# A fused cross-attention and gated feed-forward block: new instruction orders for all engines

**Trace summary.** One profiled execution on the slowest core, in us unless ns is written; L12 is line 12 of the kernel. 1 busy time (PEld: TensorE's weight loads), 2 busy tenths in 40 slices (PEclk: granted clock), 3 DMA queues, 4 the chain that ended last, 5 costly groups with the idle time before them and its releaser, 6 DMA issues.

```text
span 139.7 us, 3761 instructions
## 1 busy us (share of the span) xinstructions
PE 129.5 (93%) x1276; PEld 98.0 (70%) x1276; DVE 103.4 (74%) x273; ACT 90.7 (65%) x204; POOL 100.3 (72%) x179
## 2 busy tenths in 40 slices
PE   7974998987999999999999999999999999999990
PEld 2324664564566897689779985997667988988870
DVE  4949799977678469787888849878546996676622
ACT  3314599799488877875964889674992556851610
POOL 7463995999999798787788492554697999761530
PEclk9999599999999999999999999999999999999999
DMA  4579990499968930030199106000041062020222
GB/s 139 164 223 359 388 304 9 88 199 195 144 121 155 127 75 0 5 75 5 38 207 195 21 0 150 5 0 0 0 42 38 5 153 77 2 77 2 75 82 89
DMA packets 32033, 14.08 MB, mean 101 GB/s; under 512 B 25588, under 2 KB 31240, under 8 KB 32008
## 3 DMA queue, kind: packets, MB, share of 16 engines
q1 hardware_dynamic: 31968, 13.77, 42.9%
q10 hardware_dynamic: 40, 0.01, 0.1%
HBM read 5.52 MB, written 2.10 MB: 55 GB/s over the span
## 4 chain that ended last, share of the span: by engine, by line
PE 71%; POOL 9%; DMA 7%; DVE 6%; issue 2%; SPq 2%; ACT 0%; POOLq 0%; ACTq 0%; DVEq 0%
PE ps L1426 31%; PE ps L1452 15%; PE ps L1352 4%; DMA x_sb<-in_x_dram 4%; PE ps L1358 4%; PE ps L1328 3%; PE ps L1330 3%; PE ps L1372 3%; PE ps L1283 3%; DMA n_t<-norm 2%; DVE max_cols L1076 2%; POOL rstd L635 2%; POOL q_parts L664 2%; DVE stats L936 2%; PE ps L1212 2%
## 5 line engine op out<-in xcount | busy, mean ns | idle before, releaser
L1426 PE MATMUL ps<-n_t,w_gu_t 128*128 128x256 f16 x384 | 47.7, 273 | 0.5 <-DMA n_t<-norm 0.5
L1426 PEld LDWEIGHTS ps<-n_t,w_gu_t 128*128 128x128 f16 x384 | 36.6, 98 | 6.7 <-DVE h L1131 1.6
L681 POOL TENSOR_TENSOR h<-h 128x256 f16<-128x256 f32 x48 | 31.5, 674 | 11.2 <-ACT h L843 11.2
L1120 DVE SCALAR_TENSOR_TENSOR gated<-tanh_h,ps 128x256 f32<-128x256 f32 x48 | 20.0, 416 | 13.7 <-ACT tanh_h L834 13.5
L834 ACT ACTIVATE tanh_h<-ps 128x256 f32<-128x256 f32 x48 | 18.4, 384 | 15.2 <-PE ps L1426 15.1
L1452 PE MATMUL ps<-w_d_t,h 128*128 128x256 f16 x192 | 24.9, 273 | 0.0
L786 ACT ACTIVATE probs<-ps,exp_bias 128x512 f32<-128x512 f32 x32 | 21.6, 689 | 4.5 <-PE ps L1330 4.1
L1076 DVE TENSOR_REDUCE max_cols<-ps 128x4 f16<-128x512 f32 x32 | 20.7, 683 | 3.8 <-PE ps L1283 3.0
L1131 DVE SCALAR_TENSOR_TENSOR h<-ps,gated 128x256 f32<-128x256 f32 x48 | 20.4, 424 | 2.0 <-DVE gated L1120 0.4
L843 ACT ACTIVATE h<-h 128x256 f16<-128x256 f32 x48 | 18.6, 412 | 2.6 <-DVE h L1131 2.3
L1452 PEld LDWEIGHTS ps<-w_d_t,h 128*128 128x128 f16 x192 | 18.3, 98 | 2.8 <-issue 0.8
(11 more groups left out here) (100 smaller groups left out, 187.3 us busy)
## 6 DMA issues: line engine op xcount, KB each, us to landing
x_sb<-in_x_dram SPq DMA_DIRECT2D x8, 256.0 KB, 8.8
out_dram<-x_sb SPq DMA_DIRECT2D x8, 256.0 KB, 2.3
kv<-in_ctx_dram SPq DMA_DIRECT2D x4, 256.0 KB, 6.5
w_raw<-in_L_ffn_w_gate_dram SPq DMA_DIRECT2D x1, 768.0 KB, 7.8
w_raw<-in_L_ffn_w_up_dram SPq DMA_DIRECT2D x1, 768.0 KB, 9.4
w_raw<-in_L_ffn_w_down_dram SPq DMA_DIRECT2D x1, 768.0 KB, 8.1
q_stacks<-q_parts SPq DMA_TRANSPOSE x12, 3.4
n_t<-norm SPq DMA_TRANSPOSE x7, 3.1
```

The source lines that it names most:

```text
L681: pool.tensor_tensor(h16[:, r % 2, m, 1, :], h32[:, n % NHB, :], h16[:, r % 2, m, 0, :], ALU.subtract).then_inc(h_low, 1)
L1120: mine(dve.scalar_tensor_tensor(out=gated[:, n % 2, :], in0=tanh_h[:, n % 2, :], scalar=1.0, in1=got[:, 0:SH], op0=ALU.add, op1=ALU.mult))
L1426: ins = pe.matmul(dst, lhs, rhs, start=(w == 0 and (k, l) == terms[0]), stop=(k, l) == terms[-1], skip_group_check=True)
```

**Starting point.**

| what | value |
|---|---|
| measured, median of three | 141.36 us |
| span of the profiled execution | 139.7 us |
| TensorE busy | 129.5 us (93%), 1276 instructions |
| VectorE busy | 103.4 us (74%) |
| GpSimd busy | 100.3 us (72%) |
| ScalarE busy | 90.7 us (65%) |
| share of TensorE in the chain that ended last | 71% |
| TensorE busy from 40 to 120 us | 79.5 us of 80 |

**Task.**

```python
def attention(memory, query, seq_mask, b):        # 4 x 512 x 512, 4 x 512 x 256, 8 heads of 32
    Q = split_heads(query, 8) * 32 ** -0.5
    K, V = split_heads(memory[..., :256], 8), split_heads(memory[..., 256:], 8)
    logits = einsum('bhqd,bhkd->bhqk', Q, K) + b[0] - 1e30 * (1 - mask)
    return merge_heads(softmax(logits) @ V)

def ffn(x, w_gate, w_up, w_down):                 # integer weights / 127, hidden 768
    return (silu(x @ wg.T) * (x @ wu.T)) @ wd.T

x = x + tanh(g_xattn[0]) * attention(ctx_2048, layernorm(x), mask_BxS2_ik0, b)
x = x + tanh(g_ffn[0]) * ffn(layernorm(x), w_gate, w_up, w_down)
```

**Change tried.** All five lists are new. In TensorE's list eight groups of constant products (25 in all) become two (2 and 4), and the row maxima of halves 4 and 5, all scores of half 3 and two steps of those of half 4 now stand ahead of the first gate products `hi0.0` (halves are counted from 0). The other engines' lists follow this order. VectorE computes the query copy `du0` after `sa2` as before, but without `na1` between them. SyncE issues the loads of rows 2 and 3 ahead of the gates and the gate and up weights, and its list begins with the transpose of the gate weights. The tanh of the gates becomes a step `tg` that stands later in ScalarE's list. (Long lists are cut here.)

```diff
@@ -55,7 +55,7 @@
 W_LIMIT = 2047.0
 H_SHRINK = 1.0 / 8.0
 SQUARES = 512
-WARM_UP = (4, 3, 3, 3, 3, 3, 3, 3)
+WARM_UP = (2, 4)
 FIRST_WARM_UP = 14
 K_LIMIT = 7500.0
 SHUT_OUT = -42496.0
@@ -142,52 +142,55 @@
          "la": "low1", "lb": "low2", "du": "dup", "kp": "k_parts", "kr": "k_rest", "ks": "k_stack", "qs": "q_stack",
          "qn": "q_turn", "rm": "row_max", "mx": "max_t", "sc": "scores", "wo": "weigh_o", "wd": "weigh_d",
          "oc": "o_copy", "at": "attn_t", "nt": "n_t", "nn": "n_turn", "hi": "hidden", "pr": "product",
-         "hs": "h_split", "do": "down", "fi": "finish", "jp": "jump"}
+         "hs": "h_split", "do": "down", "fi": "finish", "jp": "jump", "tg": "gate_tanh"}
 
 
 ORDER = {
     "sp": """
-        qn2 wn0 qn3 wn1 wn2 nn0 qn4 qn5 nn1 nn2 qn6 fi0 nn3 qn7 nn4 fi1 nn5 nn6 fi2 fi3 fi4 fi5 fi6 fi7""",
+        wn0 qn2 qn3 qn4 qn5 wn1 nn0 wn2 nn1 qn6 fi0 nn2 qn7 fi1 nn3 fi2 nn4 nn5 fi3 nn6 fi4 fi5 fi6 fi7""",
     "pe": """
-        wu1 mt ft wu2 wu5 qs0.0 ks0 qs0.1 wu0 qs1.0 rm0.0 rm0.1 rm0.2 rm0.3 wu4 rm1.0 rm1.1 mx0 qs1.1 wu7 sc0.0 sc0.1
-        sc0.2 sc0.3 wo0.0 rm1.2 rm1.3 wo0.1 wd0.0 wd0.1 mx1 ks1.0 ks1.1 sc1.0 at0.0 at0.1 sc1.1 sc1.2 rm2.0 rm2.1 wo1.0
-        sc1.3 rm2.2 wu3 rm2.3 rm3.0 rm3.1 wo1.1 wd1.0 wd1.1 mx2 wu6 sc2.0 rm3.2 at1.0 sc2.1 rm3.3 at1.1 sc2.2 sc2.3
-        wo2.0 mx3 ks2.0 hi0.0 hi0.1 wo2.1 wd2.0 wd2.1 hi0.2 hi0.3 sc3.0 sc3.1 hi0.4 at2.0 hi0.5 at2.1 sc3.2 do0.0 hi1.0
-        hi1.1 wo3.0 sc3.3 ks2.1 hi1.2 rm4.0 rm4.1 hi1.3 wo3.1 wd3.0 wd3.1 hi1.4 rm4.2 do0.1 at3.0 hi1.5 rm4.3 do0.2
-        ks3.0 do0.3 mx4 do0.4 do0.5 sc4.0 at3.1 hi2.0 sc4.1 hi2.1 sc4.2 sc4.3 wo4.0 hi2.2 rm5.0 rm5.1 hi2.3 rm5.2 wo4.1
-        wd4.0 wd4.1 hi2.4 rm5.3 do1.0 do1.1 do1.2 at4.0 at4.1 hi2.5 mx5 hi3.0 ks3.1 sc5.0 hi3.1 sc5.1 do1.3 hi3.2 sc5.2
-        rm6.0 rm6.1 hi3.3 do1.4 do1.5 sc5.3 hi3.4 wo5.0 hi3.5 wo5.1 wd5.0 wd5.1 rm6.2 rm6.3 hi4.0 hi4.1 do2.0 do2.1
 ...
+        mt ks0 qs0.0 qs0.1 wu0 rm0.0 rm0.1 rm0.2 rm0.3 wu1 mx0 qs1.0 qs1.1 sc0.0 sc0.1 ft rm1.0 rm1.1 rm1.2
+        rm1.3 sc0.2 wo0.0 sc0.3 ks1.0 ks1.1 mx1 wo0.1 wd0.0 sc1.0 wd0.1 sc1.1 rm2.0 ks2.0 rm2.1 rm2.2 sc1.2
+        sc1.3 rm2.3 wo1.0 at0.0 at0.1 mx2 rm3.0 wo1.1 wd1.0 sc2.0 rm3.1 sc2.1 rm3.2 wd1.1 sc2.2 sc2.3 rm3.3
+        wo2.0 ks2.1 at1.0 rm4.0 mx3 wo2.1 rm4.1 wd2.0 sc3.0 rm4.2 wd2.1 rm4.3 sc3.1 sc3.2 at1.1 mx4 at2.0 rm5.0
+        sc3.3 wo3.0 rm5.1 sc4.0 rm5.2 ks3.0 wo3.1 sc4.1 wd3.0 rm5.3 hi0.0 wd3.1 hi0.1 mx5 sc4.2 at2.1 ks3.1
+        hi0.2 sc4.3 wo4.0 hi0.3 at3.0 sc5.0 do0.0 hi0.4 sc5.1 hi0.5 wo4.1 wd4.0 at3.1 hi1.0 hi1.1 do0.1 rm6.0
+        do0.2 hi1.2 do0.3 rm6.1 do0.4 do0.5 hi1.3 wd4.1 do1.0 rm6.2 hi1.4 at4.0 sc5.2 hi1.5 do1.1 do1.2 rm6.3
+        hi2.0 wo5.0 do1.3 mx6 sc5.3 hi2.1 hi2.2 do1.4 do1.5 hi2.3 wo5.1 at4.1 sc6.0 hi2.4 wd5.0 sc6.1 do2.0
+        rm7.0 rm7.1 do2.1 wd5.1 hi2.5 do2.2 hi3.0 rm7.2 sc6.2 rm7.3 hi3.1 at5.0 hi3.2 do2.3 wo6.0 mx7 do2.4
 ...
     "dve": """
-        sa0 fr kp0 sa1 na0 mc kr0 sa2 na1 du0 br mt ft du1 ks0 kp1 sa3 rm0.0 rm0.1 rm0.2 rm0.3 rm1.0 eb sa4 sa5 kp2
-        rm1.1 du2 sa6 rm1.2 rm1.3 sa7 ks1.0 du3 at0.0 at0.1 rm2.0 sb0 kp3 rm2.1 rm2.2 rm2.3 du4 rm3.0 rm3.1 rm3.2 at1.0
-        rm3.3 at1.1 sb1 du5 pr0.0 pr0.1 pr0.2 pr0.3 pr0.4 pr0.5 at2.0 at2.1 pr1.0 pr1.1 sb2 rm4.0 rm4.1 pr1.2 pr1.3
-        rm4.2 at3.0 rm4.3 pr1.4 pr1.5 ys at3.1 fi0 sb3 pr2.0 du6 pr2.1 rm5.0 pr2.2 pr2.3 rm5.1 du7 rm5.2 rm5.3 pr2.4
-        at4.0 at4.1 pr2.5 pr3.0 sb4 pr3.1 pr3.2 pr3.3 fi1 rm6.0 rm6.1 pr3.4 pr3.5 rm6.2 rm6.3 pr4.0 pr4.1 ck at5.0 pr4.2
 ...
+        sa0 br kp0 kr0 na0 sa1 kp1 mc sa2 du0 mt ks0 na1 rm0.0 rm0.1 du1 rm0.2 rm0.3 sa3 fr eb ft du2 rm1.0
+        rm1.1 rm1.2 rm1.3 kp2 sa4 du3 ks1.0 sa5 rm2.0 rm2.1 rm2.2 rm2.3 at0.0 du4 at0.1 rm3.0 kp3 rm3.1 rm3.2
+        sb0 rm3.3 du5 at1.0 rm4.0 rm4.1 rm4.2 rm4.3 sa6 at1.1 at2.0 rm5.0 rm5.1 sb1 rm5.2 rm5.3 sa7 pr0.0 pr0.1
+        at2.1 pr0.2 at3.0 pr0.3 du6 sb2 ys pr0.4 pr0.5 at3.1 pr1.0 pr1.1 rm6.0 pr1.2 fi0 sb3 rm6.1 pr1.3 rm6.2
+        pr1.4 at4.0 rm6.3 pr1.5 du7 pr2.0 pr2.1 fi1 pr2.2 at4.1 pr2.3 pr2.4 rm7.0 sb4 rm7.1 pr2.5 rm7.2 pr3.0
 ...
     "act": """
-        ha0 ha1 qs0.0 qs0.1 qs1.0 wc0 ha2 wc1 mx0 qs1.1 sc0.0 sc0.1 sc0.2 ha3 sc0.3 oc0.0 ha4 wc2 mx1 oc0.1 sc1.0 ks1.1
-        sq0 sc1.1 sq1 sc1.2 sc1.3 oc1.0 sq2 ha5 hb0 mx2 oc1.1 sc2.0 ha6 sc2.1 sq3 oc2.0 mx3 sc2.2 sc2.3 hi0.0 ks2.0
-        hi0.1 ha7 hb1 hi0.2 hs0.0 hs0.1 hi0.3 oc2.1 sc3.0 hs0.2 hi0.4 hi0.5 sc3.1 hs0.3 hs0.4 hs0.5 hi1.0 hi1.1 sc3.2
-        ks2.1 sc3.3 hs1.0 oc3.0 hi1.2 hs1.1 hi1.3 sq4 hb2 hs1.2 oc3.1 sq5 hi1.4 hs1.3 hi1.5 ks3.0 mx4 sc4.0 hi2.0 sc4.1
-        sq6 sc4.2 hi2.1 hs1.4 sc4.3 hs1.5 oc4.0 hi2.2 hb3 hs2.0 hi2.3 oc4.1 hs2.1 hs2.2 hs2.3 hi2.4 hs2.4 hi2.5 mx5
 ...
+        ha0 qs0.0 ha1 qs0.1 ha2 wc0 mx0 qs1.0 qs1.1 sc0.0 sc0.1 ha3 sc0.2 oc0.0 sc0.3 ks1.1 mx1 tg sc1.0 oc0.1
+        sc1.1 ks2.0 ha4 sc1.2 sc1.3 oc1.0 mx2 ha5 sc2.0 sc2.1 oc1.1 sc2.2 sc2.3 oc2.0 ks2.1 mx3 wc1 sc3.0 hb0
+        oc2.1 sc3.1 mx4 sc3.2 sc3.3 oc3.0 wc2 sc4.0 sc4.1 ha6 hi0.0 ks3.0 oc3.1 mx5 hs0.0 hi0.1 hb1 ks3.1 hs0.1
+        hi0.2 sc4.2 sc4.3 hi0.3 sq0 hs0.2 hs0.3 hi0.4 oc4.0 hi0.5 sc5.0 sq1 sq2 hi1.0 hs0.4 hs0.5 hi1.1 sc5.1
+        sq3 hi1.2 hs1.0 hs1.1 hb2 hs1.2 sq4 sq5 hi1.3 oc4.1 ha7 hi1.4 hs1.3 hi1.5 hs1.4 hb3 sc5.2 hi2.0 hs1.5
 ...
     "pool": """
-        sa0 sa1 la0 la1 sa2 na2 kp1 sa3 na3 la2 sa4 sa5 na4 la3 sa6 la4 sa7 at0.0 at0.1 na5 sb0 nb0 na6 lb0 kp2 la5
-        at1.0 at1.1 na7 sb1 nb1 lb1 la6 hs0.0 hs0.1 kp3 hs0.2 hs0.3 at2.0 hs0.4 at2.1 hs0.5 sb2 nb2 lb2 hs1.0 at3.0
-        hs1.1 hs1.2 hs1.3 la7 at3.1 sb3 nb3 hs1.4 hs1.5 lb3 hs2.0 hs2.1 hs2.2 hs2.3 hs2.4 at4.0 at4.1 sb4 nb4 hs2.5 lb4
-        hs3.0 hs3.1 hs3.2 hs3.3 hs3.4 at5.0 hs3.5 hs4.0 hs4.1 at5.1 sb5 nb5 lb5 hs4.2 hs4.3 at6.0 at6.1 hs4.4 sb6 nb6
 ...
+        sa0 la0 sa1 sa2 la1 na2 la2 sa3 na3 kp1 la3 kp2 sa4 na4 sa5 la4 na5 at0.0 at0.1 la5 kp3 sb0 nb0 lb0
+        at1.0 sa6 at1.1 at2.0 na6 sb1 nb1 la6 hs0.0 sa7 lb1 at2.1 hs0.1 hs0.2 at3.0 hs0.3 na7 sb2 nb2 at3.1
+        hs0.4 hs0.5 hs1.0 hs1.1 lb2 hs1.2 sb3 nb3 hs1.3 la7 hs1.4 lb3 hs1.5 at4.0 hs2.0 at4.1 hs2.1 hs2.2 sb4
+        hs2.3 nb4 hs2.4 hs2.5 hs3.0 lb4 hs3.1 at5.0 hs3.2 hs3.3 at5.1 hs3.4 sb5 hs3.5 nb5 lb5 hs4.0 at6.0 at6.1
 ...
 }
 
 
@@ -516,13 +519,13 @@
             load_kv(sp, 0)
             load_x(sp, 1)
             load_kv(sp, 1)
+            load_x(sp, 2)
+            load_x(sp, 3)
             for n, g in enumerate((g_xattn, g_ffn, attn_b)):
                 sp.dma_start(gates[:, n:n + 1], g.partition_broadcast(P)).then_inc(gates_loaded, 16)
-            load_x(sp, 2)
             for i, w in ((0, w_gate), (1, w_up)):
                 sp.dma_start(w_raw[:, i, :].rearrange("p (m d) -> p m d", d=D),
                              w.rearrange("(m p) d -> p m d", p=P)).then_inc(w_loaded[i], 16)
-            load_x(sp, 3)
             sp.dma_start(w_raw[:, 2, :].rearrange("p (t h) -> p t h", h=HID),
                          w_down.rearrange("(t p) h -> p t h", p=P)).then_inc(w_loaded[2], 16)
             for b in range(2, B):
@@ -719,9 +722,9 @@
                                     ("q_stack", old // 2, 2 * (old % 2) + 1) if which == 1 else ("n_t", old)))
                         full, high, _ = norm_parts(step)
                         act.activation(high, full, ACT.Copy).then_inc(norm_high, 1)
-                        if step == ("high", 1, 1):
-                            act.wait_ge(gates_loaded, 48)
-                            act.activation(tanh_g[:, :], gates[:, 0:2], ACT.Tanh).then_inc(tanh_ready, 1)
+                    elif kind == "gate_tanh":
+                        act.wait_ge(gates_loaded, 48)
+                        act.activation(tanh_g[:, :], gates[:, 0:2], ACT.Tanh).then_inc(tanh_ready, 1)
                     elif kind == "mask_parts":
                         act.activation(max_sel[:, :, :], head_rows[:, :].unsqueeze(2).to_broadcast((P, NH, P)),
                                        ACT.Copy).then_inc(selector_ready, 1)
```

More of the change, by code:

```diff
@@ L164 @@
-        hi7.5 do6.2 do6.3 do6.4 do6.5 do7.0 do7.1 do7.2 do7.3 do7.4 do7.5""",
-    "dve": """
-        sa0 fr kp0 sa1 na0 mc kr0 sa2 na1 du0 br mt ft du1 ks0 kp1 sa3 rm0.0 rm0.1 rm0.2 rm0.3 rm1.0 eb sa4 sa5 kp2
-        rm1.1 du2 sa6 rm1.2 rm1.3 sa7 ks1.0 du3 at0.0 at0.1 rm2.0 sb0 kp3 rm2.1 rm2.2 rm2.3 du4 rm3.0 rm3.1 rm3.2 at1.0
-        rm3.3 at1.1 sb1 du5 pr0.0 pr0.1 pr0.2 pr0.3 pr0.4 pr0.5 at2.0 at2.1 pr1.0 pr1.1 sb2 rm4.0 rm4.1 pr1.2 pr1.3
-        rm4.2 at3.0 rm4.3 pr1.4 pr1.5 ys at3.1 fi0 sb3 pr2.0 du6 pr2.1 rm5.0 pr2.2 pr2.3 rm5.1 du7 rm5.2 rm5.3 pr2.4
-        at4.0 at4.1 pr2.5 pr3.0 sb4 pr3.1 pr3.2 pr3.3 fi1 rm6.0 rm6.1 pr3.4 pr3.5 rm6.2 rm6.3 pr4.0 pr4.1 ck at5.0 pr4.2
-        rm7.0 rm7.1 pr4.3 at5.1 rm7.2 rm7.3 sb5 pr4.4 pr4.5 at6.0 at6.1 fi2 sb6 fs pr5.0 pr5.1 at7.0 at7.1 pr5.2 pr5.3
-        sb7 pr5.4 pr5.5 fi3 pr6.0 pr6.1 pr6.2 pr6.3 pr6.4 pr6.5 fi4 pr7.0 pr7.1 pr7.2 fi5 pr7.3 pr7.4 pr7.5 fi6 jp fi7""",
@@ L173 @@
-    "act": """
```

(43 more changed lines are left out.)

**After the run.** Change in run time: -1.2%.

The changed kernel took 139.08 us (138.24 to 139.52, 20 runs), the kernel before 141.41 us (139.50 to 142.09, 20 runs), on the same chip. The ratio of their runs is 0.9882, with a 95% interval of 0.9853 to 0.9910. The profiled execution spans 137.2 us, 2.5 us less than before.

What follows compares the result with a forecast made beforehand. The prediction took TensorE to bound the kernel, busy for 129.5 of 139.7 us. Its terms, 2.3 + 2.7 - 1.5 = 3.5 us, gave 137.5 us, with a range of 134.0 to 140.6 us.

Steps and rivals of the forecast that it cites:

- first term: At the start: with two row loads issued first, query transposes begin at about 10 us instead of 12.30: 2.3 us gained.
- second term: After 12.3 us: constant products cut from sixteen (4.5 us) to six (at least 1.3 us) gain 2.5 to 3 us.
- The prediction's condition: Front: the 2.5 to 3 us come only if useful work, with row maxima pulled ahead, fills the holes.
- charge of 1.5 us for low clock: Front, 10 to 25 us: busier VectorE and a longer pause can drop the clock to 0.50; 1.5 us given back.
- strongest way to a slower end: Front: clock stays at 0.50 without fillers, some 8 us of matmuls doubles: about 144 us (over 1% slower: 0.09).

**Why the prediction had the direction right and the size too large.**

The forecast was 137.5 us, 3.5 us less by its sum; measured were 139.08 us against 141.41 us, 2.3 us less at the median and 1.2% less by the ratio (0.9882), where the forecast implied 2.7%. The time lies in the range of 134.0 to 140.6 us.

**The main cause of the gain is the order of the loads.** With only the loads of rows 2 and 3 put ahead of gates and weights, in the old lists, the kernel took 139.22 us, the same as the whole change; with the new lists but the old loads it took 140.64 us, 0.3% under the kernel before and, by its interval (0.9932 to 1.0009), not told from it. The prediction's first term named this mechanism: VectorE's query copy stood behind statistics whose load landed at 10.25 us. It was right. Its size was 2.3 us where the first query transposes moved by 1.6 us: the load now lands at 7.87 us, but other steps of VectorE keep the statistics until 9.29 us. With the loads alone the time fell by 1.1% (ratio 0.9888), about the 1.5 us by which the transposes moved there. Its median fell by 2.2 us, and the part beyond the start is the clock, which the prediction did not count here: half of the old kernel's executions had a mean granted clock below 0.99 and were 1.7 to 2.1 us longer, and with the new loads in the old lists none of six did.

**The step that failed is the second term: that fewer constant products are worth 2.5 to 3 us if useful work fills the holes.** Taken out alone they bring nothing. The old lists with the new loads took 139.61 us without sixteen of them and 139.22 us with them, at a mean clock of 0.995 or more in both; the old lists without any of the 25 took 141.45 us, at a lower clock. In the front TensorE is not what the others wait for: without the sixteen its busy time in two windows of 5 us fell by 0.9 us each and nothing came earlier. The prediction's condition, that useful work fills the holes, was met, and at 60 us it showed; but the sum had no term for what the new order costs TensorE afterwards, which took it back. In the whole change the term was worth nothing that can be told: ratio 0.9882, against 0.9888 with the loads alone. The prediction took TensorE's 93% of busy time as the bound of the whole kernel. Part of that busy time was these products, in holes between waits for other engines.

**Useful work was pulled forward, but most of the lead was paid out again.** At 60 us of the profiled executions the changed kernel had done 41.4 us of useful matmuls, the old lists with the new loads 39.2 us; at 120 us it was 97.3 against 96.9 us. The new list cuts the 32-column attention products into 27 runs instead of 16, and each run costs 0.225 us of entering and leaving: 6.1 against 3.6 us. That this costs time was shown by making 24 runs out of 16 in the old list, with no work added: 143.64 us, ratio 1.0187, and 1.8 us at equal clock, as eight runs more would have it. Undoing the splits in halves 4 to 7 of the changed kernel gave 138.23 us against 139.07 us beside it; undoing them in halves 0 to 3 made it slower, 140.08 us, with TensorE waiting 2.3 us longer between 20 and 60 us. The rest of the lead went into waits behind 60 us that the old order did not have, 1.6 us in the profiled execution; removing 0.8 us of them alone changed the time by 0.2 us, less than can be told, and with the sums of the back halves side by side again it came to 137.71 us (ratio 0.9787).

**The charge of 1.5 us for low clock was too high for what it costs.** The clock did fall to 0.50 for 3 us behind a pause of 4 us, and the mean clock was 0.988 or less in 31 of 32 executions. But the profiled execution before, from which the sum starts, had as long a stretch at 0.50. With the pause filled by more constant products the clock stayed at 1.00, and the kernel took 138.56 us, about 0.5 us less. The old order pays more for the same stretch, the 1.7 to 2.1 us above. The strongest way to a slower end, a clock that stays low through the front without constant products, did not come: with the new loads and without sixteen of them the clock was 1.00 in the windows from 10 to 35 us.

What stays open: why the clock fell in half of the old kernel's executions and not in the others, what share of the split's cost in the old list is due to sums that come later, and how the splits in the front speed up the other engines.

**What to carry to other kernels.**

Before filler work on an engine is counted as a gain, ask what waits for that engine there: take it out alone and see. When the steps of two kinds are dealt out among each other, look at what a change from one kind to the other costs in the chain; eleven more runs of another tile shape took 2.5 us, and they were worth it only in the front. One load that lands late can hold a whole in-order engine: issued at 4.17 us behind three small loads it landed at 10.23 us, and issued at 2.74 us ahead of them at 7.87 us; moving two lines gave all of the gain that hundreds of moved steps were there for. Before two medians are subtracted, compare the granted clock of the executions behind them.

**What the hardware showed beyond this.**

A run of products with 32-column tiles costs TensorE about 0.10 us on entering and 0.125 us on leaving at the full clock, on top of 0.43 us for eight records. f32 products of full width between f16 ones cost nothing extra.

The same kernel can have a stretch of low clock in some executions and not in others: of 74 executions of the kernel before, 37 had a mean granted clock below 0.99, and on each of four chips they were 1.7 to 2.1 us longer.

VectorE's `k_parts` took 1.32 us, beginning at 7.92 us, while GpSimd's `q_parts` ran from 7.80 to 8.95 us; an instruction of the same line and shape took 0.41 us at 4.59 us. That 0.9 us lies ahead of the query copy and is part of why the start gained 1.6 us and not more, which was argued from the rows and not tried. Advanced Engine Details and Errata of the Trainium skill says, under VectorE Performance Modes, that VectorE's second port to the on-chip memory is shared with GpSimd, and that GpSimd's instructions and those of VectorE in a mode with two ports block each other. The row agrees with that; whether this instruction ran in such a mode no run here shows.
